# Attention block on eight cores: GpSimd's pair of tiles waits for all of VectorE's additions of the section in front

**Profile.** The page is one execution under the profiler, slowest core; times in us unless marked ns, Lnnn a source line. Parts: engine busy times, 40 slices in busy tenths (PEclk is TensorE's granted clock), DMA queues, the critical chain, the costliest instruction groups (busy, mean ns, idle before and its releaser), DMA issues.

```text
span 233.9 us, 3306 instructions; the slowest of 8 cores (231.2 to 233.9 us)
## 1 busy us (share of the span) xinstructions
PE 213.7 (91%) x1208; PEld 114.9 (49%) x1208; DVE 200.2 (86%) x226; ACT 162.5 (69%) x174; POOL 66.4 (28%) x31
## 2 busy tenths in 40 slices
PE   7798799998989939999999999999985999899992
PEld 7686684553355513544465445536531355345461
DVE  3487879999999997998799989989999699589952
ACT  2266299899867843899777979997776377777500
POOL 8418744002700191002500460053008300430000
PEclk9979999999999985999999999999999799999998
DMA  6936443331200101133200212430003000200203
GB/s 129 299 123 225 151 169 135 135 136 63 75 0 0 62 30 48 63 140 115 88 3 3 90 45 101 150 148 11 3 0 92 0 0 22 72 0 0 79 14 90
DMA packets 10260, 18.17 MB, mean 78 GB/s; under 512 B 1152, under 2 KB 2304, under 8 KB 10240
## 3 DMA queue, kind: packets, MB, share of 16 engines
q1 hardware_dynamic: 10240, 17.90, 22.7%
HBM read 3.22 MB, written 2.10 MB: 23 GB/s over the span
## 4 chain that ended last, share of the span: by engine, by line
PE 57%; DVE 29%; issue 7%; DMA 3%; ACT 1%; DVEq 0%; POOL 0%; SPq 0%; POOLq 0%
PE st L882 20%; PE po L897 17%; DVE acc_v L681 16%; PE pj L822 6%; PE pj L759 5%; DMA xs<-x 3%; PE pj L790 2%; DVE scaled L544 2%; DVE xl L555 1%; PE st L905 1%; ACT probs L477 1%; DVE norms L653 1%; DVE by_head L561 1%; DVE gn L518 1%; PE pj L940 1%
## 5 line engine op out<-in xcount | busy, mean ns | idle before, releaser
L477 ACT ACTIVATE probs<-st,neg_bound 128x1024 f32<-128x1024 f32 x128 | 137.0, 1114 | 41.9 <-PE st L882 38.4
L681 DVE TENSOR_TENSOR acc_v<-acc_v,probs 128x2048 f32<-128x2048 f32 x39 | 93.1, 2388 | 1.2
L882 PE MATMUL st<-qs,ks 128*128 128x512 f32 x256 | 81.4, 430 | 3.6 <-ACT probs L477 2.9
L389 POOL TENSOR_TENSOR acc_g<-probs 128x1024 f32<-128x1024 f32 x16 | 47.4, 2984 | 125.9 <-ACT probs L477 125.9
L882 PEld LDWEIGHTS st<-qs,ks 128*128 128x128 f32 x256 | 43.1, 192 | 53.2 <-ACT probs L477 29.1
L897 PE MATMUL po<-probs,v 128*32 128x512 f32 x512 | 62.6, 607 | 0.0
L897 PEld LDWEIGHTS po<-probs,v 128*32 128x32 f32 x512 | 13.6, 110 | 32.2 <-issue 30.4
L681 DVE TENSOR_TENSOR acc_v<-acc_g,probs 128x2048 f32<-128x2048 f32 x8 | 18.3, 2284 | 0.0
L905 PE MATMUL st<-group_mean 128*128 128x128 f32 x80 | 14.2, 354 | 1.7 <-DVE group_mean L494 1.7
L790 PE MATMUL pj<-acc_v,ones 128*32 128x512 f32 x56 | 9.2, 730 | 6.4 <-DVE acc_v L681 6.4
L905 PEld LDWEIGHTS st<-group_mean 128*128 128x128 f32 x80 | 13.5, 265 | 2.5 <-DVE group_mean L494 1.7
(11 more groups left out here) (137 smaller groups left out, 200.0 us busy)
## 6 DMA issues: line engine op xcount, KB each, us to landing
qs<-part_h SPq DMA_DIRECT2D x16, 256.0 KB, 2.5
ks<-part_h SPq DMA_DIRECT2D x12, 256.0 KB, 2.5
qs<-part_l SPq DMA_DIRECT2D x8, 256.0 KB, 2.4
ks<-part_l SPq DMA_DIRECT2D x6, 256.0 KB, 2.4
out<-xs SPq DMA_DIRECT2D x3, 512.0 KB, 4.2
xs<-x SPq DMA_DIRECT2D x4, 256.0 KB, 4.6
xs<-x SPq DMA_DIRECT2D x1, 1024.0 KB, 9.3
ks<-oh SPq DMA_DIRECT2D x4, 256.0 KB, 2.7
```

The source lines that it names most:

```text
L389: nc.gpsimd.tensor_tensor(acc_g[:, hs, :], probs[:, (T - 1) % RING, hs, :], probs[:, T % RING, hs, :], ALU.add).then_inc(added_g, 1)
L477: nc.scalar.activation(probs[:, T % RING, 2 * h:2 * h + 2, :], st[h][:, :, :], ACT.Exp, bias=neg_bound[:, g:g + 1], scale=SCALE).then_inc( ...
L681: nc.vector.tensor_tensor(acc_v[:, :, :], before[:, :, :], probs[:, T % RING, :, :], ALU.add).then_inc(added_v, 1)
L882: ins = nc.tensor.matmul(st[e][:, j, :], ks[0:K, g, 2 * e + j, P * m:P * m + P], qs[0:K, g, 2 * e + j, HALF * h:HALF * h + HALF], start=Tr ...
```

**Starting point.**

- median of 3 runs: 235.18 us (234.74 to 235.28)
- profiled execution, its own time: 235.71 us
- span of its slowest core (core 0): 233.9 us (all cores 231.2 to 233.9)
- granted TensorE clock, mean of each core: 0.963 to 0.984
- PE busy: 213.7 us (91%)
- DVE busy: 200.2 us (86%)
- ACT busy: 162.5 us (69%)
- POOL busy: 66.4 us (28%)
- L681 DVE additions, 47: 93.1 + 18.3 us
- L389 POOL additions, 16: 47.4 us, mean 2984 ns
- chain that ended last: PE 57%, DVE 29%, issue 7%

**Computes.**

```python
xn = _group_norm(x, scale, bias).reshape(B, Cc, N)          # B=16, Cc=256, N=1024, 8 groups
q, k, v = (einsum('oc,bcn->bon', w, xn) + b[None, :, None] for each of wq, wk, wv)
q, k, v = (t.reshape(B, 8, 32, N) for t in (q, k, v))
attn = softmax(einsum('bhcn,bhcm->bhnm', q, k) / sqrt(32), axis=-1)
out = einsum('bhnm,bhcm->bhcn', attn, v).reshape(B, Cc, N)
return x + (einsum('oc,bcn->bon', wo, out) + bo[None, :, None]).reshape(x.shape)
```

**Modification.** GpSimd's wait ahead of a section's pair of tiles asks for all six of VectorE's additions of the section in front (`VEC_ADDED * S`), not only for the first of them, which reads `acc_g`.

```diff
                             pool.wait_ge(exp_done, 2 * T + h + 1)
                             if S > 0 and h == 0:
-                                pool.wait_ge(added_v, VEC_ADDED * (S - 1) + 1)
+                                pool.wait_ge(added_v, VEC_ADDED * S)
                             nc.gpsimd.tensor_tensor(acc_g[:, hs, :], probs[:, (T - 1) % RING, hs, :],
```

**Effect.** Run time went down by 2.5%.

The kernel after takes 229.18 us (median of 4 runs, 228.83 to 229.86), against 235.06 us before in the same series. The ratio is 0.9754, with a 95% interval of 0.9729 to 0.978. The predicted time was 229.2 us. In some executions of these kernels the cores of one die ran at a lower clock and the kernel took 243 us or more; the times given here leave those out.

What follows compares the result with a forecast made beforehand. TensorE was taken to bound most of the span, standing still for VectorE at two section borders. From 235.2 us, less 4.0 (collisions) and 3.0 (clock), plus 1.0 (deduction), came 229.2 us, range 226.5 to 232.5.

Steps and rivals of the forecast that it cites:

- the removed collision: Borders into sections 2 and 6: the last addition ends 2.0 us earlier at each, 4.0 us that TensorE waited for.
- the clock: Behind the two long waits: most clock loss goes, 0.9 us per sums product, about as much in products behind; 3.0 us.
- the step that at the other borders GpSimd starts within or behind the last addition and nothing moves: Borders other than those into sections 2 and 6: GpSimd already starts within or behind the last addition, so no change.
- The deduction of 1.0 us: GpSimd's pair ends 0.6 us later, holding VectorE's cast; VectorE's next section starts only 1.8 us earlier: 1.0 us taken off.

**Why the time was right and one step of the reasoning was not.**

The main cause: VectorE's additions (L681) and GpSimd's halves (L389) did not run at the same time, and GpSimd used to get between VectorE's last two additions of a section. GpSimd's two halves took 8.12 us around such an addition and 4.69 us without one. The last addition ended 2 us late at the borders into sections 2 and 6 (counted from 0; the last two took 6.65 and 6.67 us, now 4.68), and TensorE waited for it ahead of the product that sums over the partitions (L790). With the longer wait at these two borders alone the kernel took 229.16 us, the same as with all of them (229.18), against 235.06 us before; its ratio to before is 0.9733.

Right: the removed collision. I counted 4.0 us for the two borders; the additions show 1.97 and 1.99 us, and TensorE's waits of 3.81 and 2.62 us became 1.85 and 0.

Right in kind, a little large: the clock. I counted 3.0 us for the products behind the waits running at the full clock again, 0.9 us in each sums product and about as much behind it. The sums products gave that (0.79 and 0.84 us), the products behind them gave half of it. Behind the second border the sums product fell from 1.90 to 1.06 us and the scores from 1.95 to 1.55. Behind the first the sums product fell from 1.93 to 1.14 us, but the scores stayed at 2.08, and the product with the values fell from 2.95 to 2.49: the granted clock from 87 to 95 us is 0.79, after 0.64. The intervals behind the two borders became 1.23 and 1.25 us shorter, 2.5 us in all on core 0. This term differs by core: behind the first border two cores of the kernel before had no more to lose than the kernel after (24.1 us), while the mean over the cores fell by 1.0 us there and by 1.4 us behind the second.

Wrong: the step that at the other borders GpSimd starts within or behind the last addition and nothing moves. The additions do not move there, but what VectorE does between GpSimd's two halves does. At the border into section 5 VectorE's small multiplication L561, 0.17 us when free, came just behind the start of GpSimd's second half and was held 2.18 us. In the kernel after it gets in ahead of the second half (0.46 us). With the longer wait at this border alone, two runs took 230.75 and 231.74 us, so that wait alone is worth about 4 us. In it GpSimd begins 0.15 us after the addition has ended, in place of at once, and that let L561 in. VectorE is then 1.7 us earlier through section 5, and has begun its last addition before GpSimd is ready at the next border. With the wait at the five borders other than those into sections 2 and 6, the kernel took 231.7 us.

It is a race, and the longer wait does not settle it. A half takes 2.37 us. In the traces L561 took about 2.2 us where it came 2.39 to 2.55 us behind the start of GpSimd's first half, and at most 0.48 us where it came 1.9 to 2.2 us behind it; between 2.24 and 2.32 us both are seen. On core 7 of the kernel after it came 2.53 us behind the start: L561 was held 2.22 us in spite of the wait, and VectorE's last addition was still what TensorE waited for at the next border (0.72 us). The collision at that border was gone all the same, and this core was one of the two shortest. On core 0 of the kernel after, L561 came 1.95 us behind the start, and most of that shift is TensorE's own: its sums product stands 1.06 us behind the end of the last addition, in place of 1.40 us.

These gains do not add up. The stretch from section 4's sums product to section 6's takes 47.64 us before, 44.06 with the wait at border 6 alone, 43.68 with the wait at border 5 alone and 43.63 with both. The wait at border 5 takes VectorE off the path; the wait at border 6 alone leaves it there, with 0.65 us of waiting in place of 2.62. In the kernel before, the chain of waits runs through L561 and all of VectorE's additions of the section. In the kernel after, it has only TensorE, ScalarE and issue time there. Chain of core 0 of before, then of after, start us, us, what:

```profile
157.94 2.18 DVE by_head L561
...
174.73 2.21 DVE acc_v L681
...
177.03 4.29 DVE acc_v L681
181.32 0.14 issue
181.46 0.95 PE pj L790
```

```profile
170.43 1.07 issue
171.50 0.46 ACT probs L477
171.96 0.56 issue
172.52 1.11 ACT probs L477
173.63 0.04 issue
173.68 0.73 PE st L882 x2
174.41 1.85 PE po L897 x16
```

The deduction of 1.0 us came out as 0.7 us, and in another place. I put it to GpSimd's pair holding the cast, which it does at the border into section 2 (L617 1.28 us, 0.43 before), but TensorE lost nothing that can be seen behind that border. What it lost is seen elsewhere: between the sums products of sections 0 and 1 it takes 25.68 us with all waits and 25.38 with the two alone, and between those of sections 3 and 4 it takes 23.13 and 22.79 us. In the first place it goes with VectorE's scaling L544, which GpSimd's later first half holds longer (2.23 us, 1.95 before). In the second the small multiplication L561 ahead of it is held 1.81 us (1.35 before) and the cast L617 1.38 us (0.69 before); how that reaches TensorE was not traced. On core 7 of the kernel after, L561 took 0.48 us and the cast 0.43 us, and this interval is 22.77 us as before. So on core 0 it is -4.0 for the collisions and -2.5 for the clock, about -0.7 more through border 5 and +0.7 for the later starts: -6.5 us between the sums products. The last two terms, one of them unforeseen, cancelled. The medians fell by 5.9 us, where the prediction had 6.0. That the time was met to 0.1 us is luck in part: the clock was counted 0.5 us too large, the deduction 0.3 us too large, and 0.7 us through border 5 were not counted at all.

The clock alone would not have done it. With the collisions left in and TensorE kept busy through its waits, the kernel took 234.45 us, 0.9 us less than the kernel before: 2.75 us were won behind the first border and more than given back in the next two intervals, where GpSimd's pair now held VectorE longer and a new collision left TensorE waiting 2.44 us.

The Trainium skill, in SBUF — State Buffer, section "Who interferes with whom", states that a VectorE instruction with two SBUF inputs contends with a GpSimd instruction that reads SBUF, and that VectorE instructions with at most one SBUF input outside the 2-port modes do not contend. Its section "SBUF: two separate sides" states that of two such instructions the one that starts first gets the shared ports for its whole length. The traces agree: the additions and L561 are held until a half ends, while L614, which has one input in PSUM, takes 0.69 us in the midst of GpSimd's pair. The section "Who interferes with whom" says that issue order decides who blocks; L561 on core 7, held 2.18 us in the kernel before and not held at all with the wait at border 5 alone, is such a case.

**What to carry to other kernels.**

Where two engines lock each other out instruction by instruction, look at what stands right behind each GpSimd instruction, not only at what overlaps it: a 0.17 us instruction can cost 2 us, and 0.15 us of shift can flip the order. Look at every core: one of them may have lost such a race that the others won. Put the off-path engine's work where the other engine waits anyway, as here behind the section's last addition. Do not add up such gains: time the places singly. Here two collisions in a row were one gain, and keeping TensorE at the full clock moved the collision to the next border.

**What the runs showed of the hardware.**

- The waiting engine gets its turn between two instructions of the other that stand back to back: between VectorE's two additions from 80.02 us on in the kernel before, GpSimd's half got in, with 0.1 us between the end of one addition (82.31) and the recorded start of the next (82.41). The recorded start is not the real one: the held addition counts as 4.26 us busy in place of 2.29, and GpSimd's half that starts inside an addition counts the wait too (3.75 us from 80.77, in place of 2.37).
- VectorE's transposes (L601, L606, 0.71 us), the reciprocal (L603, 0.25 us) and the reductions of PSUM (L653, 0.69 us) keep their times while GpSimd adds. The cast L617 (0.43 to 1.28 us) and the scaling L544 (0.54 to 2.23 us) do not.
- TensorE's wait of 1.85 us at the border into section 2 was followed by a granted clock of 0.79 on core 0 from 87 to 95 us (scores 2.08 us), but of 1.00 from 85 to 93 us on core 7 of the same execution (scores 1.19 us). With TensorE busy in the wait, core 0's interval behind it is 22.55 us in place of 24.08.
